# Turning the logits matmul round and giving half of the layernorm to GpSimd, in a kernel of attention and routed experts

## The chip, the cores and the metric

The kernel runs on one core of a Trainium2 chip. The metric is the device time of one execution in microseconds (us); less is better.

## The reference

x is (4, 1024, 256) in f32. One layernorm feeds two branches, and both are added to x:

```python
xn = _layernorm(x)                                  # no scale, no bias
# attention branch: 16 heads of 16, weights from the position alone, used as a convolution
z = softmax(einsum('bse,he->bsh', xn, W_A) * SCALING, axis=1)
roll[b, h, i, j] = z[b, (i - j) % S, h] if j <= i else 0
out = einsum('bhij,bjhd->bihd', roll, xn @ W_V.T) ; out = out @ W_O.T + b_O
# expert branch: 8 experts, the best 2 of each token
probs = softmax(xn @ router_w.T) ; vals, idx = top_k(probs, 2)
out = sum_e w_e * (gelu(xn @ w1[e].T) @ w2[e].T)    # H = 1024
```

Both branches begin with narrow products of xn: 16 columns for W_A and 8 for the router. The kernel has them side by side in one matrix w_cat of 256 x 32 (24 columns used).

## The kernel before, in words

The 4096 tokens are 32 tiles of 128 (NT), taken in 8 groups (NJ) of 4: group g holds the tokens 128 g to 128 g + 127 of each of the 4 batches. A pair is two tiles; there are 16 (NPAIR). Every engine has its own instruction stream, written out by hand, and the engines meet only at semaphores: `wait_ge(s, n)` holds the engine, and all that is queued behind, until s has reached n.

In the head, SyncE loads x group by group into `xw` (x_in[g]), and once a group is normalised writes it to the table `xn_table` in memory. VectorE (DVE) takes the statistics of each tile (`stats`, `aggr`, lines 766 and 770) and works out scale and shift for a group (`coefs`, 775 and 777) from the square root that ScalarE (ACT) takes (`std_of`, 414). ACT normalises all four tiles in place (`norm`, 420). TensorE turns each pair (`turn`, 554: four 128x128 transposes into a bank of PSUM, with the identity of `cf`), and ACT (428), for every fourth pair DVE (782), copies the turned pair into `xnT`. TensorE then multiplies (`logits`, 563): the turned x is stationary (128x128), and the 32 columns of w_cat move, so that the logits come out with tokens in the partitions, as the routing needs them. The halves of the logits are copied out by ACT (483) and DVE (797) into `lgz`. TensorE's stream is: 60 matmuls on constants before x is there (`busy`, 629), turns of the group g, logits of group g - 1, and so on, then the values (`values`, 576), with the turn of the logits back for the softmax over positions (`z_turn`, 593) between them.

GpSimd does little in the head: it starts the copy of x into out, in four pieces, each once two groups of x have landed (357), and later the gathers. After the logits, DVE works out the routing: the best two experts (from line 822), the mask, the gates, the ranks and the list of tokens for each expert. Then GpSimd gathers the tokens in the order of the list (361), TensorE turns the first sorted tile (`x_turn`, 621), does the first two convolutions (672), and goes into the loop over the tiles of 256 sorted tokens, each with two expert matmuls (714, 741 to 743), a part of the convolution and a part of the projection.

ACT's and TensorE's order in the head:

```python
            for g in range(NJ):                 # ACT
                for t in range(B * g, B * (g + 1)):
                    norm(t)
                if g + 1 < NJ:
                    std_of(g + 1)
                if g >= 1:
                    turned_in(2 * g - 2)
                    turned_in(2 * g - 1)
```

Of the kernel before, what the change touches and what calls it, by code (L numbers as in the profile page):

```python
# [10 lines left out]
ALU = mybir.AluOpType  # L11
ACT = mybir.ActivationFunctionType
AX = mybir.AxisListType

P = 128
B, S, D = 4, 1024, 256
# [4 lines left out]
NJ = S // P  # L21
# [37 lines left out]
def build(nc, x, wlz, wvT, woT, b_o, w1T, w2T, const_f, const_b, const_h, zeros, out):  # L59
# [7 lines left out]
    with ExitStack() as ctx:  # L67
# [129 lines left out]
        def sems(text):  # L197
            return [ctx.enter_context(nc.semaphore(n)) for n in text.split()]
# [7 lines left out]
        v3_moved, acc_out = sems("v3_moved acc_out")  # L206
        consts_done, zpad_done, stats_done, aggr_done, std_done, rstd_done, coef_done, xn_done = sems(
            "consts_done zpad_done stats_done aggr_done std_done rstd_done coef_done xn_done")
        tp_done, evac_act, evac_dve, lg_done, lgA_done, lgB_done, whi_done, wlo_done = sems(
            "tp_done evac_act evac_dve lg_done lgA_done lgB_done whi_done wlo_done")  # L210
        vmm_done, vhi_done, vneg_done, vlo_done = sems("vmm_done vhi_done vneg_done vlo_done")
        ztp_done, zmax_done, zneg_done, zexp_done, zrec_done, zhi_done, zsplit_done = sems(
            "ztp_done zmax_done zneg_done zexp_done zrec_done zhi_done zsplit_done")
        route, rsub_done, route_exp, mask_done, gates_done, cnt_done, order_done = sems(
# [66 lines left out]
        def _(sp):  # L281
# [12 lines left out]
            for g in range(NJ):  # L294
                sp.wait_ge(xn_done, B * (g + 1))
                sp.dma_start(xn_g[g, :, :, 0:D], xw[:, B * g:B * (g + 1), :]).then_inc(xn_out, 16)
# [55 lines left out]
        def _(pool):  # L352
            nc.gpsimd.memset(zhl[:, :, S:NZ], 0.0).then_inc(zpad_done, 1)
            for q in range(B):

                pool.wait_ge(x_in[2 * q + 1], 16)
                nc.gpsimd.dma_start(out_b[q], x_cp[q]).then_inc(x_out, 16)

# [52 lines left out]
        def _(a):  # L411
# [11 lines left out]
            def turned_in(i):  # L423
# [4 lines left out]
                nc.scalar.activation(xnT[:, i, :], ps_t[i % 4][:, :], ACT.Copy).then_inc(evac_act, 1)  # L428

            def v_hi(i):  # L430
                a.wait_ge(vmm_done, i + 1)
                b, j = i // 4, 2 * (i % 4)
                nc.scalar.activation(v_place(b)[:, 0, :, j:j + 2, :].rearrange("p h j d -> p j h d"),
                                     ps_v[i].rearrange("p (j h d) -> p j h d", j=2, h=NH),
                                     ACT.Copy).then_inc(vhi_done, 1)
# [36 lines left out]
            for g in range(NJ):  # L472
                for t in range(B * g, B * (g + 1)):
                    norm(t)
                if g + 1 < NJ:
                    std_of(g + 1)
                if g >= 1:
                    turned_in(2 * g - 2)
                    turned_in(2 * g - 1)
                if g == 6:  # L480

                    a.wait_ge(lg_done, NT // 2)
                    nc.scalar.activation(lgz[:, 0:NT // 2, :].rearrange("p t n -> p (t n)"), ps_lg[0][:, :],
                                         ACT.Copy).then_inc(lgA_done, 1)
            turned_in(NPAIR - 2)
            turned_in(NPAIR - 1)
            for i in range(NPAIR):
                v_hi(i)
# [57 lines left out]
        def _(pe):  # L546
            def turn(i):

                pe.wait_ge(xn_done, 2 * i + 2)
                if i >= 4:  # L550
                    evac_wait(pe, i - 4)
                for t in range(2):
                    for k in range(KD):
                        ins = nc.tensor.transpose(ps_t[i % 4][:, (2 * t + k) * P:(2 * t + k + 1) * P],
                                                  xw[:, 2 * i + t, k * P:(k + 1) * P], ident)
                ins.then_inc(tp_done, 1)

            def logits(i):
                evac_wait(pe, i)
                for t in (2 * i, 2 * i + 1):  # L560
                    to = ps_lg[t // (NT // 2)][:, t % (NT // 2) * NP:(t % (NT // 2) + 1) * NP]
                    for k in range(KD):
                        ins = nc.tensor.matmul(to, xnT[:, i, (2 * (t % 2) + k) * P:(2 * (t % 2) + k + 1) * P],  # L563
                                               wcat[:, k, :], start=(k == 0), stop=(k == KD - 1),
                                               skip_group_check=True)
                    ins.then_inc(lg_done, 1)

# [14 lines left out]
            def minus_hi(i):  # L582
# [4 lines left out]
                                 start=False, stop=True, skip_group_check=True).then_inc(vneg_done, 1)  # L587

            def z_turn():
                pe.wait_ge(lgA_done, 1)  # L590
                pe.wait_ge(lgB_done, 1)
                for j in range(NJ):
                    ins = nc.tensor.transpose(psz[:, j // 4, (j % 4) * P:(j % 4 + 1) * P],
                                              lgz[:, B * j:B * (j + 1), :].rearrange("p b n -> p (b n)"), ident)
                ins.then_inc(ztp_done, 1)

# [27 lines left out]

            def busy():

                pe.wait_ge(consts_done, 5)
                for _ in range(NWARM):
                    nc.tensor.matmul(psz[:, 0, 0:D], first_t[:, :, :].rearrange("p e t -> p (e t)")[:, 0:P],
                                     first_e[:, :, :].rearrange("p t e -> p (t e)"), start=True, stop=True,  # L630
                                     skip_group_check=True)

            busy()
            pe.wait_ge(cf_in, 16)
            for i in range(2):
                turn(i)
            pe.wait_ge(wcat_in, 16)
            for g in range(1, NJ):
                turn(2 * g)
                turn(2 * g + 1)  # L640
                logits(2 * g - 2)
                logits(2 * g - 1)
            logits(NPAIR - 2)
            logits(NPAIR - 1)
            pe.wait_ge(wv_in, 16)
            pe.wait_ge(cb_in, 16)
            for i in range(NPAIR):
                values(i)
                if i >= 1:
                    minus_hi(i - 1)  # L650
                if i == 1:
                    z_turn()
                if i == 3:
                    counts()
                if 0 <= i - 8 < NBLK:
                    list_block(i - 8)
                if i == NPAIR - 1:
                    x_turn(0)
# [97 lines left out]
        def _(v):  # L756
# [38 lines left out]

            v.wait_ge(lg_done, NT)
            nc.vector.tensor_copy(lgz[:, NT // 2:NT, :].rearrange("p t n -> p (t n)"), ps_lg[1][:, :]
# [40 lines left out]

            v.wait_ge(ztp_done, 1)
            nc.vector.tensor_reduce(zst[:, 0:1], psz[:, :, :].rearrange("p a n -> p (a n)"), AX.X,  # L840
# [220 lines left out]
```

## Time and profile before

| what | value |
|---|---|
| median of 3 runs | 567.94 us |
| lowest and highest of them | 554.43 and 570.7 us |
| the profiled execution: its own time | 554.94 us |
| its span, first to last instruction | 553.1 us |
| granted TensorE clock, mean | 0.992 |
| busy: TensorE, ACT, DVE, GpSimd | 534.7, 270.1, 257.7, 223.6 us |

The profile is of one execution. PE is TensorE's matmul, PEld its weight load, DVE VectorE, ACT ScalarE, POOL GpSimd, SP SyncE; a q behind a name is the engine's queue. A matmul in f32 shows as two instructions, so that the 8 of a group are 16 in the rows; a transpose shows as one. The granted clock is a share of full speed. Lines (L563) are those of the kernel.

### The profile page before, as it was taken

To read this page: it belongs to the slowest core of one execution; us is meant where nothing else is said; L and a number is where in the kernel's file an instruction comes from. 1 tells how busy PE (TensorE), PEld (TensorE's weight loads), DVE (VectorE), ACT (ScalarE), POOL (GpSimd) and SP (SyncE) were. 2 spreads that over 40 slices of the span, in tenths; PEclk is the share of its full clock that TensorE was granted. 3 is DMA by queue.
4 is the path that set the end of the run, shared out by engine and by line. 5 is a ranking of instruction groups with operands and counts; after the bars stand their busy time and mean duration, and the time that the engine had idled before them with its cause. 6 is when DMAs were issued, how large, how long until landed. Compare 5 with 4: busy or idle time off the path is not lost.

```text
span 553.1 us, 14890 instructions
## 1 busy us (share of the span) xinstructions
PE 534.7 (97%) x5602; PEld 479.2 (87%) x5602; DVE 257.7 (47%) x526; ACT 270.1 (49%) x497; POOL 223.6 (40%) x173
## 2 busy tenths in 40 slices
PE   7999979999999999999999999999999999999993
PEld 6888768888999999999899999999999988888993
DVE  5749834343444444444444444444444444434441
ACT  5946854555444444444444444444444454333450
POOL 1004131333444444362535354445443544555633
PEclk9989999999999999999999999999999999999998
DMA  9992789777567666775667676656666544434332
GB/s 305 407 283 28 257 298 294 201 199 205 126 179 164 163 153 174 217 175 150 163 167 175 153 184 152 176 145 181 157 170 147 105 80 92 66 59 64 60 50 41
DMA packets 56260, 90.82 MB, mean 164 GB/s; under 512 B 4464, under 2 KB 35056, under 8 KB 55856
## 3 DMA queue, kind: packets, MB, share of 16 engines
q1 hardware_dynamic: 38208, 62.66, 35.2%
q0 software_dynamic: 17984, 27.18, 28.1%
q8 instruction: 53, 0.87, 0.6%
q14 instruction: 15, 0.12, 0.1%
HBM read 71.04 MB, written 23.50 MB: 171 GB/s over the span
## 4 chain that ended last, share of the span: by engine, by line
PE 85%; DMA 9%; DVE 1%; issue 1%; ACT 1%; SPq 1%; POOL 1%; POOLq 0%; DVEq 0%; ACTq 0%
PE bank L714 29%; PE bank L741 10%; PE bank L742 10%; PE bank L743 10%; PE bank L672 9%; PE bank L696 5%; PE bank L576 3%; DMA x_normed<-x 3%; PE bank L621 2%; PE bank L563 2%; DMA toeplitz<-z_reversed 2%; DMA out<-attn_rows 2%; DMA out<-y,list 2%; PE bank L687 1%; DMA x_sorted<-xn_table,list 1%
## 5 line engine op out<-in xcount | busy, mean ns | idle before, releaser
L524 ACT ACTIVATE gelu<-bank 128x512 f32<-128x512 f32 x136 | 81.2, 597 | 222.3 <-PE bank L714 220.9
L382 POOL DMA_INDIRECT out<-y,list x68 | 112.3, 1651 | 180.8 <-DMA out<-attn_rows 92.7
L714 PE MATMUL bank<-xT_split,w1s 128*128 128x256 bf16 x1632 | 183.7, 273 | 1.1 <-issue 1.1
L714 PEld LDWEIGHTS bank<-xT_split,w1s 128*128 x1632 | 159.6, 98 | 19.7 <-issue 1.2
L974 DVE TENSOR_TENSOR gelu_lo<-gelu,gelu_hi 128x512 bf16<-128x512 f32 x136 | 94.2, 693 | 116.2 <-ACT gelu_hi L525 116.2
L742 PE MATMUL bank<-w2s,gelu_hi 128*128 x544 | 148.3, 273 | 0.0
L743 PE MATMUL bank<-w2s,gelu_lo 128*128 x544 | 148.3, 273 | 0.0
L741 PE MATMUL bank<-w2s,gelu_hi 128*128 x544 | 148.3, 273 | 0.0
L361 POOL DMA_INDIRECT x_sorted<-xn_table,list x72 | 80.9, 1124 | 47.0 <-issue 20.7
L991 DVE TENSOR_SCALAR y<-bank,gate 128x256 f32<-128x256 f32 x68 | 32.6, 483 | 105.0 <-PE bank L743 82.1
L525 ACT ACTIVATE gelu_hi<-bank 128x512 bf16<-128x512 f32 x136 | 80.5, 592 | 0.0
L672 PEld LDWEIGHTS bank<-v_split,toeplitz 128*128 128x128 bf16 x1536 | 59.7, 97 | 3.8 <-issue 2.2
L672 PE MATMUL bank<-v_split,toeplitz 128*128 128x128 bf16 (+7 forms) x1536 | 60.0, 195 | 2.3 <-ACT attn_conv L459 1.4
L742 PEld LDWEIGHTS bank<-w2s,gelu_hi 128*128 128x128 bf16 x544 | 53.2, 98 | 9.0
L741 PEld LDWEIGHTS bank<-w2s,gelu_hi 128*128 128x128 bf16 x544 | 53.3, 98 | 6.4
L743 PEld LDWEIGHTS bank<-w2s,gelu_lo 128*128 128x128 bf16 x544 | 53.2, 98 | 6.1
L395 POOL DMA_DIRECT2D out<-attn_rows x16 | 21.6, 1350 | 52.3 <-DVE attn_rows L968 49.9
L696 PE MATMUL bank<-w_o,attn_outT 128*128 128x256 f32 x128 | 34.1, 394 | 0.4 <-ACT attn_outT L516 0.4
L576 PE MATMUL bank<-w_v,xnT 128*128 128x256 f32 x128 | 32.2, 399 | 0.0
L459 ACT ACTIVATE attn_conv<-bank 128x256 f32<-128x256 f32 x32 | 20.7, 647 | 23.2 <-PE bank L672 22.7
L576 PEld LDWEIGHTS bank<-w_v,xnT 128*128 128x128 f32 x128 | 25.0, 199 | 4.2
L953 DVE TENSOR_TENSOR xT_split<-bank,xT_split 128x512 bf16<-128x512 f32 x35 | 24.0, 685 | 8.6 <-ACT xT_split L465 8.6
(115 smaller groups left out, 409.2 us busy)
## 6 DMA issues: line engine op xcount, KB each, us to landing
toeplitz<-z_reversed SPq DMA_DIRECT2D x32, 1024.0 KB, 6.8
w_stage<-w1T SPq DMA_DIRECT2D x16, 512.0 KB, 5.8
w_stage<-w2T SPq DMA_DIRECT2D x16, 512.0 KB, 5.6
x_normed<-x SPq DMA_DIRECT2D x8, 512.0 KB, 7.2
xn_table<-x_normed SPq DMA_DIRECT2D x8, 512.0 KB, 11.1
out<-attn_rows POOLq DMA_DIRECT2D x16, 256.0 KB
x_sorted<-xn_table,list POOLq DMA_INDIRECT x72, 3.2
out<-y,list POOLq DMA_INDIRECT x68
```

What stands on the lines that cost most here:

```text
L361: nc.gpsimd.indirect_dma_start(out=xs[:, n % 2, m, :], out_offset=None, in_=xn_dram[:, :], in_offset=bass.IndirectOffsetOnAxis(ap=idt[:, 2 ...
L382: nc.gpsimd.indirect_dma_start(out=out[:, :], out_offset=bass.IndirectOffsetOnAxis(ap=idt[:, 2 * n + m:2 * n + m + 1], axis=0), in_=y[:, m ...
L524: nc.scalar.activation(act[:, q % 2, :], ps_h[q][:, :], ACT.Gelu)
L525: nc.scalar.activation(gh[:, 2 * q:2 * q + 2, :].rearrange("p c n -> p (c n)"), ps_h[q][:, :], ACT.Gelu).then_inc(gelu_done, 1)
L576: ins = nc.tensor.matmul(ps_v[i][:, h * D:(h + 1) * D], xnT[:, t // 2, (2 * (t % 2) + k) * P:(2 * (t % 2) + k + 1) * P], wv[:, k, :], star ...
L672: ins = nc.tensor.matmul(ps_c[:, k:NJ, h * HD:(h + 1) * HD], tz[:, j % 2, h, tl, (NJ - 1 - k) * P:(NJ - k) * P], v, start=(k == 0 and tl + ...
L696: ins = nc.tensor.matmul(ps_o[o], aoT[:, o, c, :], wo[:, c, :], start=(c == 0), stop=(c == KD - 1))
L714: ins = nc.tensor.matmul(o, w1s[:, e, wl, k, c * P:(c + 1) * P], xT[:, xl, k, :], start=(k == 0 and wl + xl == 0), stop=(k == KD - 1 and w ...
L741: nc.tensor.matmul(ps_y[m], hi, w2s[:, e, c, D:2 * D], start=(c == 0), stop=False)
L742: nc.tensor.matmul(ps_y[m], hi, w2s[:, e, c, 0:D], start=False, stop=False)
L743: ins = nc.tensor.matmul(ps_y[m], lo, w2s[:, e, c, 0:D], start=False, stop=(c == KH - 1))
L974: nc.vector.tensor_tensor(gl[:, 2 * q:2 * q + 2, :].rearrange("p c n -> p (c n)"), act[:, q % 2, :], gh[:, 2 * q:2 * q + 2, :].rearrange(" ...
```

## The change

The logits are computed the other way round: w_cat is stationary and the turned x moves, 128 columns at a time. Batch b of a group writes to the partitions 32 b to 32 b + 31 of `psz`, so each product takes 32 of the array's 128 columns. The result has batch and head in the partitions, positions along the row, which is what the softmax over positions reads; `z_turn` goes. For the routing each half of it (four groups) is copied by ACT into `ez` (free at that time), turned by TensorE with 4 transposes into the bank where the logits stood before, and copied to `lgz` as before.

Of the four tiles of a group ACT normalises two and GpSimd the other two; a semaphore of its own (xnp_done) tells of the latter, and the turns of odd pairs and SyncE's writes of the table wait for it. The copies of x into out stand in GpSimd's stream behind the norms of groups 1, 3, 5 and 7, and wait for the load of that group. TensorE gets three further runs of 8 matmuls on constants: behind the turns of pairs 0, 1 and 2. DVE's reduction for the softmax waits for the last logits in place of the turn of z.

```diff
             for g in range(NJ):
-                sp.wait_ge(xn_done, B * (g + 1))
+                sp.wait_ge(xn_done, 2 * (g + 1))
+                sp.wait_ge(xnp_done, 2 * (g + 1))
                 sp.dma_start(xn_g[g, :, :, 0:D], xw[:, B * g:B * (g + 1), :]).then_inc(xn_out, 16)
...
-            for q in range(B):
-
-                pool.wait_ge(x_in[2 * q + 1], 16)
-                nc.gpsimd.dma_start(out_b[q], x_cp[q]).then_inc(x_out, 16)
+
+            def norm(t):
+                nc.gpsimd.tensor_scalar(xw[:, t, :], xw[:, t, :], rstd[:, t:t + 1], nmr[:, t:t + 1], ALU.mult,
+                                        ALU.add).then_inc(xnp_done, 1)
+
+            for g in range(NJ):
+                pool.wait_ge(coef_done, g + 1)
+                for t in range(B * g + 2, B * (g + 1)):
+                    norm(t)
+                if g % 2 == 1:
+
+                    pool.wait_ge(x_in[g], 16)
+                    nc.gpsimd.dma_start(out_b[g // 2], x_cp[g // 2]).then_inc(x_out, 16)
...
+            def logits_out(h):
+
+                a.wait_ge(lg_done, NJ // 2 * (h + 1))
+                nc.scalar.activation(ez[:, h * S // 2:(h + 1) * S // 2], psz[:, h, :], ACT.Copy).then_inc(lgT_done, 1)
...
             for g in range(NJ):
-                for t in range(B * g, B * (g + 1)):
+                for t in range(B * g, B * g + 2):
                     norm(t)
...
-                if g == 6:
-
-                    a.wait_ge(lg_done, NT // 2)
+                if g == 5:
+                    logits_out(0)
+                if g == 7:
+
+                    a.wait_ge(lgt_done, 1)
                     nc.scalar.activation(lgz[:, 0:NT // 2, :].rearrange("p t n -> p (t n)"), ps_lg[0][:, :],
                                          ACT.Copy).then_inc(lgA_done, 1)
             turned_in(NPAIR - 2)
             turned_in(NPAIR - 1)
+            logits_out(1)
...
-                pe.wait_ge(xn_done, 2 * i + 2)
+                if i % 2 == 0:
+                    pe.wait_ge(xn_done, i + 2)
+                else:
+                    pe.wait_ge(xnp_done, i + 1)
...
-            def logits(i):
-                evac_wait(pe, i)
-                for t in (2 * i, 2 * i + 1):
-                    to = ps_lg[t // (NT // 2)][:, t % (NT // 2) * NP:(t % (NT // 2) + 1) * NP]
-                    for k in range(KD):
-                        ins = nc.tensor.matmul(to, xnT[:, i, (2 * (t % 2) + k) * P:(2 * (t % 2) + k + 1) * P],
-                                               wcat[:, k, :], start=(k == 0), stop=(k == KD - 1),
-                                               skip_group_check=True)
-                    ins.then_inc(lg_done, 1)
+            def logits(g):
+
+                evac_wait(pe, 2 * g)
+                evac_wait(pe, 2 * g + 1)
+                for k in range(KD):
+                    for b in range(B):
+                        ins = nc.tensor.matmul(psz[NP * b:NP * (b + 1), g // 4, g % 4 * P:(g % 4 + 1) * P],
+                                               wcat[:, k, :],
+                                               xnT[:, 2 * g + b // 2, (2 * (b % 2) + k) * P:(2 * (b % 2) + k + 1) * P],
+                                               start=(k == 0), stop=(k == KD - 1), skip_group_check=True)
+                ins.then_inc(lg_done, 1)
+
+            def logits_turn(h):
+
+                pe.wait_ge(lgT_done, h + 1)
+                for j in range(NJ // 2):
+                    ins = nc.tensor.transpose(ps_lg[h][:, j * P:(j + 1) * P],
+                                              ez[:, (h * NJ // 2 + j) * P:(h * NJ // 2 + j + 1) * P], ident)
+                ins.then_inc(lgt_done, 1)
...
-            busy()
+            busy(NWARM)
             pe.wait_ge(cf_in, 16)
             for i in range(2):
                 turn(i)
+                busy(8)
             pe.wait_ge(wcat_in, 16)
             for g in range(1, NJ):
                 turn(2 * g)
+                if g == 1:
+                    busy(8)
                 turn(2 * g + 1)
-                logits(2 * g - 2)
-                logits(2 * g - 1)
-            logits(NPAIR - 2)
-            logits(NPAIR - 1)
+                logits(g - 1)
+                if g == 6:
+                    logits_turn(0)
+            logits(NJ - 1)
+            logits_turn(1)
...
-                if i == 1:
-                    z_turn()
...
-            v.wait_ge(lg_done, NT)
+            v.wait_ge(lgt_done, 2)
...
-            v.wait_ge(ztp_done, 1)
+            v.wait_ge(lg_done, NJ)
```

## Rows read from the trace of the kernel before

**Rows 1.** The page: busy time of TensorE, and its costliest group.

```profile
PE 534.7 (97%) x5602; PEld 479.2 (87%) x5602; DVE 257.7 (47%) x526; ACT 270.1 (49%) x497; POOL 223.6 (40%) x173
...
L714 PE MATMUL bank<-xT_split,w1s 128*128 128x256 bf16 x1632 | 183.7, 273 | 1.1 <-issue 1.1
```

**Rows 2.** The windows, head: length, busy us of each engine (instructions), clock, DMA.

```profile
1.60:5.00 3.40, 3.35 (x16) 2.41 (x17) 0.22 (x1) 0.65 (x2) 0.00 (x0) 1.00 0.95 277
5.00:8.40 3.40, 3.40 (x33) 3.02 (x31) 3.13 (x16) 0.78 (x2) 0.72 (x1) 1.00 1.08 343
...
24.00:28.00 4.00, 4.00 (x36) 3.76 (x35) 2.19 (x10) 4.00 (x10) 0.00 (x0) 1.00 0.69 278
28.00:32.00 4.00, 3.98 (x32) 3.37 (x32) 0.46 (x3) 4.00 (x11) 0.00 (x0) 1.00 0.90 281
...
35.20:39.20 4.00, 4.00 (x13) 3.23 (x13) 3.47 (x8) 0.60 (x1) 0.00 (x0) 0.57 1.11 352
```

**Rows 3.** Groups of instructions, 7 to 36 us (columns as on the page).

```profile
L420 ACT ACTIVATE x_normed<-x_normed,minus_mean_rstd,rstd 128x256 f32<-128x256 f32 x32 | 16.6, 591 | 0.9 <-DVE minus_mean_rstd L777 0.9
L563 PE MATMUL bank<-w_cat,xnT 128*128 128x32 f32 x128 | 15.6, 277 | 0.4 <-ACT xnT L428 0.4
...
L766 DVE BATCH_NORM_STATS2 stats<-x_normed 128x6 f32<-128x256 f32 x28 | 11.3, 406 | 1.4 <-DMA x_normed<-x 1.4
...
L428 ACT ACTIVATE xnT<-bank 128x512 f32<-128x512 f32 x12 | 6.5, 582 | 0.0
...
L782 DVE COPY xnT<-bank 128x512 f32<-128x512 f32 x4 | 2.7, 666 | 3.3 <-PE bank L554 3.3
...
L414 ACT ACTIVATE std<-mean_var,eps 128x4 f32<-128x4 f32 x8 | 2.3, 288 | 5.4 <-DVE mean_var L770 5.4
```

**Rows 4.** The chain that ended last, 0 to 45 us: start, length, what.

```profile
4.55 13.85 DMA x_normed<-x
...
31.84 3.58 PE bank L563 x32
35.42 5.22 PE bank L576 x16
...
40.86 0.87 PE bank L593 x8
41.73 1.73 PE bank L576 x8
```

**Rows 5.** The timeline, 0 to 36 us: start, length, instructions [idle before].

```profile
4.78 0.75 DVE L766 BATCH_NORM_STATS2 stats<-x_normed 128x6 f32<-128x256 f32 x2 [3.19 <-DMA x_normed<-x]
...
7.91 2.08 ACT L420 ACTIVATE x_normed<-x_normed,minus_mean_rstd,rstd 128x256 f32<-128x256 f32 x4 [0.44 <-DVE minus_mean_rstd L777]
...
9.85 1.04 PE L554 MATMUL bank<-const_f,x_normed 128*128 128x128 f32 x8
...
11.86 0.63 PE L554 MATMUL bank<-const_f,x_normed 128*128 128x128 f32 x4 [0.96 <-ACT x_normed L420]
...
22.63 0.16 DVE L777 SCALAR_TENSOR_TENSOR minus_mean_rstd<-mean_var,rstd 128x4 f32<-128x4 f32 x1
...
28.45 0.16 DVE L777 SCALAR_TENSOR_TENSOR minus_mean_rstd<-mean_var,rstd 128x4 f32<-128x4 f32 x1
28.58 0.58 ACT L483 ACTIVATE logits_z<-bank 128x512 f32<-128x512 f32 x1
...
35.46 0.69 DVE L797 COPY logits_z<-bank 128x512 f32<-128x512 f32 x1 [2.89 <-PE bank L563]
```

**Rows 6.** The timeline of GpSimd, 0 to 8 us.

```profile
0.76 0.31 POOL L353 MEMSET z_split<- 128x256 bf16 x1 [0.29 <-POOLq L1055]
6.91 0.72 POOL L357 DMA_DIRECT2D out<-x  x1 [5.84 <-DMA x_normed<-x]
```

**Rows 7.** The timeline of TensorE at the first sorted tile.

```profile
73.87 0.66 PE L621 MATMUL bank<-const_f,x_sorted 128*128 128x128 f32 x4 [1.22 <-DMA x_sorted<-xn_table,list]
```

More of the change, by code:

```diff
@@ L206, in build @@
         v3_moved, acc_out = sems("v3_moved acc_out")
[L207 to L210, printed above, removed]
+        consts_done, zpad_done, stats_done, aggr_done, std_done, rstd_done, coef_done, xn_done, xnp_done = sems(
+            "consts_done zpad_done stats_done aggr_done std_done rstd_done coef_done xn_done xnp_done")
+        tp_done, evac_act, evac_dve, lg_done, lgT_done, lgt_done, lgA_done, lgB_done, whi_done, wlo_done = sems(
+            "tp_done evac_act evac_dve lg_done lgT_done lgt_done lgA_done lgB_done whi_done wlo_done")
         vmm_done, vhi_done, vneg_done, vlo_done = sems("vmm_done vhi_done vneg_done vlo_done")
-        ztp_done, zmax_done, zneg_done, zexp_done, zrec_done, zhi_done, zsplit_done = sems(
-            "ztp_done zmax_done zneg_done zexp_done zrec_done zhi_done zsplit_done")
+        zmax_done, zneg_done, zexp_done, zrec_done, zhi_done, zsplit_done = sems(
+            "zmax_done zneg_done zexp_done zrec_done zhi_done zsplit_done")
         route, rsub_done, route_exp, mask_done, gates_done, cnt_done, order_done = sems(
@@ L587, in minus_hi @@
                                  start=False, stop=True, skip_group_check=True).then_inc(vneg_done, 1)
[L589 to L595, printed above, removed]
             def counts():
@@ L623, in x_turn, with busy @@
                 ins.then_inc(xtp_done, 1)
-            def busy():
+            def busy(count):
                 pe.wait_ge(consts_done, 5)
-                for _ in range(NWARM):
+                for _ in range(count):
                     nc.tensor.matmul(psz[:, 0, 0:D], first_t[:, :, :].rearrange("p e t -> p (e t)")[:, 0:P],
```

## The prediction

> **What bounds the kernel now.** I read the page first. TensorE is busy for 97% of the span [rows 1], so from the moment the tile loop runs without holes only TensorE's own work counts, and this change leaves that loop alone. What it touches is the head: layernorm, the turning of x, the logits, and the start of the routing. The windows come next: from 24 to 32 us ACT is busy for the whole of each 4 us stretch and TensorE almost as much, while DVE is at 2.19 and 0.46 us of 4 and GpSimd at nothing [rows 2]. Which of the two full engines sets the pace is answered by the groups of instructions of that stretch [rows 3]. A group g of four tiles costs ACT 4 norms at 16.6/32 = 0.52 us, one square root of 0.29 and 1.5 copies out of PSUM at 6.5/12 = 0.54, so 2.08 + 0.29 + 0.81 = 3.2 us. It costs TensorE 8 transposes (1.04 us where they stand together [rows 5]) and 16 logits instructions at 15.6/128 = 0.122 us, 1.95 us: 3.0 in all. DVE pays 4 x 0.41 for the statistics (the aggregations overlap them), about 0.35 for the coefficients and half a copy of 0.67: 2.3 us. So ACT at 3.2 leads, TensorE is right behind, and the chain goes through both. The coefficients of the sixth and the eighth group come at 22.63 and 28.45 us [rows 5], 2.9 us for a group. After the last group the chain is TensorE's: the last 32 logits instructions, then the values [rows 4].
>
> The routing on DVE starts with the copy of the second half of the logits at 35.46 [rows 5]. From there DVE's chain leads to the list, the gather and the turn of the first sorted tile, for which TensorE waited 1.22 us with nothing else to do [rows 7]. That wait matters: the head ends by DVE's chain, so the date to be forecast is 35.46, and what TensorE alone saves after it is only waited for at 73.87. I take it that each us on the first date is a us at the end: the stages behind are released by data from this chain, and from 73.87 on all follows.
>
> **The change part by part.** *Norms.* ACT loses 2 of 4 norms in a group, 1.04 us, and comes to 2.2 us. GpSimd gets 2 norms in a group, each 128x256 f32. The trace has no such instruction on GpSimd. Bounds from rows: its memset of 128x256 bf16 took 0.31 us [rows 6], ACT's norm 0.52, and I allow twice ACT's price, 1.04. I take 0.7, nearer to ACT's because it is the same work. Two are 1.4 us in a group, at 1.04 still 2.1: both under 2.3, so GpSimd sets nothing. It would have to reach 2.9/2 = 1.45 us for one to hold today's pace. DVE, which I leave unslowed, now leads among the three with 2.3.
>
> What the guidance says against this is on record: the Trainium skill, "GPSIMD Engine Reference", section 4.1 (Engine selection), tells one to put elementwise work on VectorE, though it calls one-input work "roughly line-rate". By the 1.8 cycles of 1.2 GHz for an element that its section 3.1 gives as the best case, one norm would take 0.38 us and dispatch, an estimate; no row here shows it, and the sum would stay the same.
>
> *The four out<-x copies* were queued on GpSimd as soon as their x had landed, the first at 6.91 us [rows 6]; now each stands behind the norms of its group, so the first goes out at about 11.9 and the others follow with their groups. Behind them on GpSimd stand the next norms, which lose the 0.72 us that such an issue took [rows 6], every second group. They are needed only in tile 0. The cost is nothing, and there is a gain: DVE was waiting for x until 18.4 (4.55 plus 13.85) [rows 4] while the copies shared the DMA engines. With the first copy 5 us later x comes sooner. From 4.78 [rows 5] to 18.4 five groups landed, 2.7 us each; the first copy alone is as many bytes as two groups, so without it in the way I expect less than 2.4.
>
> *Pace.* With DVE at 2.3 and some friction I take 2.4 us for a group. The first norm starts at 7.91 [rows 5], so the last coefficients come at 7.9 + 7 x 2.4 = 24.7 instead of 28.45.
>
> *Logits turned round.* 16 instructions in a group stay 16, but each now streams 128 columns of f32 over w_cat, into one quarter of the array's columns. The nearest row is the values matmul, 256 columns of f32: eight in 1.73 us [rows 4], 0.216 each, so 0.108 for 128. One after the other 16 take 1.73 us; today's price of 1.95 is the upper bound, as the weights are narrower. If all four quarters ran together it would be 4 x 0.108 = 0.43. Each f32 matmul is two instructions on the same quarter, and only neighbours b and b+1 can overlap as the loop is written, which gives half, 0.87. With a little for the change between full and narrow shapes I take L = 1.0 us, and keep 0.43 and 1.95 for the range.
>
> *Fillers.* Three times 8 matmuls of 128x256 bf16 at 183.7/1632 = 0.113 us [rows 1] are 2.7 us of TensorE. One idle time that they fill is the 0.96 us before 11.86 [rows 5]. The rest pushes TensorE back: from 9.9 us four turns at 0.52 and three fillers at 0.9 end at 14.7, then the first logits.
>
> *TensorE's sum.* 14.7 + L, six groups of 1.04 + L, the last logits L, and the turn of the first half 0.52 (four transposes): 21.5 + 8L. Then the new piece of the chain: ACT copies the half out (0.58 like the same copy today [rows 5], with 0.2 for the signal), TensorE turns it (0.52), with 0.2 for signals: 23.0 + 8L. With L = 1.0 DVE's copy starts at 31.0. The other bound is from the coefficients: last norms and turns 2.1 us after them, copy 0.8, logits 1.2, and 1.9 for copy, turn and signals as above: 24.7 + 6.0 = 30.7. The bounds are close together and each stage delays the other a little, so I take 31.2. The gain is 35.46 - 31.2 = 4.3 us.
>
> *ACT's copy of the turned first half and of the first logits* (0.58 each, at g = 5 and 7) adds one copy, hidden in ACT's slack of 0.1 to 1.0 us a group; uncovered it costs 0.6. *The old turn of z* (8 transposes, 0.87 us on the chain [rows 4]) goes. The maximum waits now for the last logits instead, long past when DVE comes to it. *The clock:* granted 0.57 from 35.2 to 39.2 [rows 2], behind a run of nothing but 32-column logits; the first 16 values instructions took 5.22 us instead of 2 x 1.73, so 1.8 us. Of the two levels, 1.2 and 2.4 GHz, that is the lower for most of the stretch. If it stays away, TensorE has 0.9 + 1.8 us in hand, but all of it ends in the wait before 73.87, so I count it as nothing.
>
> *Sum.* The profiled execution took 554.94 us with a span of 553.1. 554.94 - 4.3 = 550.6. The median shown, 567.94, lies 13 us above this execution, which agrees with the lowest of the three, 554.43. No row of the one trace shows where an execution spends those 13 us; compared with the median my time is 3% less, compared with its like 0.8% less.
>
> **The rivals.** *The quarters don't overlap (slower).* With 16 instructions in sequence TensorE leads: at L = 1.95 DVE's copy starts at 23.0 + 15.6 = 38.6, 3.1 us later than now, so 558.1. It decides from L = (35.46 - 23.0)/8 = 1.56. For it: a single f32 matmul already is a pair on the same quarter, and nothing in the trace overlaps. Against: the weights are a quarter as wide, and today's 0.122 us for 32 streamed columns shows loading, not streaming. The Trainium skill, "TensorE: Matmul & The Clock Gate", Part 3 (Packing small matmuls), says that a weight load overlaps running matmuls only if it goes to other rows, which here it never does. The same page reports 2.38 times for three column tiles, and no run here shows either.
>
> *Arrival of x or GpSimd sets the pace.* If x still comes every 2.7 us, or a norm on GpSimd takes 1.35, the group is 2.7: 7.9 + 18.9 + 6.0 = 32.8, a gain of 2.6, so 552.3. For it: the chain stood on the load of x until 18.4.
>
> *The clock falls inside the new head.* TensorE is idle more often between narrow matmuls. The first 16 filler matmuls took 3.35 us, the next 33 took 3.40 [rows 2], so that half speed is real even where the column says 1.00. A head wholly at the lower level pays the 1.04 and 1.0 us of each group twice: 8 x 2 = 16 us more against slack of 0.3 x 8, about 13, so 564. That is also what would explain the 13 us of the other two executions: the idle times before 11.86 could leave TensorE at the lower level. Then the fillers take that away, the kernel lands at my 551 each time, and against 568 it is 3% faster.
>
> *It does nothing.* The head is shorter but the list's chain or DMA takes the gain back (xn_table, const and copies still have to be moved): 554.9.
>
> **How the numbers follow.** Forecast 551 us, 0.5, within it 0.2 that the comparison is with an execution like the median, so that it shows as faster by over 2%. Quarters in sequence 0.15 (558). Pace by x or GpSimd 0.13 (552). Clock at the lower level in the head 0.14, of which half is slower than its like by over 2% (564 up). Nothing 0.08. Faster by over 2% comes to 0.24, slower by over 2% to 0.08, within 2% to 0.68; 2% is about what a measurement of this kernel can tell from no change. The range goes from 545 (L = 0.43, pace 2.0, and 1.8 of the clock given back) to 563, which takes in the sequence case and most of the clock case.
>
> **What would show it.** In the trace of the changed kernel: coefficients of the last group near 24.7; 16 narrow matmuls in 1.0 us; a GpSimd norm of 0.7; DVE's copy of the logits at 31.2 instead of 35.46; TensorE waiting more than 1.22 us before the first sorted tile is turned; granted clock at 1.00 up to 40 us. It is wrong if a group's logits take over 1.56 us, if the tile loop starts at the same time though the logits come sooner, or if the clock is down between 12 and 30 us.

## The result and the profile after

The changed kernel takes 550.9 us, median of 12 runs (550.14 to 553.42). The kernel before took 568.28 us in as many runs: four lie between 554.14 and 555.88, eight between 567.94 and 570.7, and the ratio, 0.9937 with an interval of [0.9913, 0.9961], leaves such long executions out, so 0.6% less. The changed kernel has no long execution. The profiled one took 552.17 us with a span of 549.8.

The page of the changed kernel, first the busy times, then the granted clock and the DMA share in 40 slices (answers to [rows 1]):

```profile
PE 525.7 (96%) x5626; PEld 469.3 (85%) x5626; DVE 257.2 (47%) x526; ACT 263.7 (48%) x483; POOL 231.3 (42%) x189
...
PEclk9999999999999999999999999999999999999998
DMA  9984878776566666766667676676766454444332
```

TensorE has 9 us less to do than in [rows 1], and the span lost only 3.3: the rest was work under cover. The windows of the head (columns as in [rows 2]):

```profile
16.00:20.00 4.00, 2.80 (x44) 1.83 (x42) 3.93 (x20) 3.88 (x9) 2.69 (x5) 1.00 1.04 402
20.00:24.00 4.00, 2.98 (x41) 2.27 (x43) 3.93 (x22) 3.60 (x9) 2.31 (x5) 1.00 1.22 442
24.00:28.00 4.00, 3.27 (x51) 2.64 (x45) 0.95 (x4) 4.00 (x10) 1.91 (x4) 1.00 1.19 440
...
31.00:35.00 4.00, 4.00 (x22) 3.44 (x20) 3.47 (x8) 0.88 (x2) 0.00 (x0) 1.00 1.04 395
```

TensorE is no longer full, and DVE is from 16 to 24 us, at 3.93 of 4. ACT is still busy for 3.6 to 4.0 us of each 4. The groups from 7 to 36 us, against [rows 3]:

```profile
L575 PE MATMUL bank<-const_f,x_normed 128*128 128x128 f32 x64 | 8.9, 277 | 2.0 <-ACT x_normed L430 2.0
L357 POOL TENSOR_SCALAR x_normed<-x_normed,rstd,minus_mean_rstd 128x256 f32<-128x256 f32 x16 | 8.8, 555 | 15.4 <-DVE minus_mean_rstd L802 15.4
L430 ACT ACTIVATE x_normed<-x_normed,minus_mean_rstd,rstd 128x256 f32<-128x256 f32 x16 | 8.7, 595 | 0.9 <-DVE minus_mean_rstd L802 0.9
...
L585 PE MATMUL bank<-xnT,w_cat 128*32 128x128 f32 x128 | 5.1, 278 | 1.5 <-ACT xnT L438 1.2 <-DVE xnT L807 0.3
```

A norm costs GpSimd 8.8/16 = 0.55 us, as much as it costs ACT. The 128 logits instructions take 5.1 us of TensorE instead of 15.6. The timeline, against [rows 5, 6]:

```profile
7.76 0.43 DVE L791 BATCH_NORM_STATS2 stats<-x_normed 128x6 f32<-128x256 f32 x1 [1.55 <-DMA x_normed<-x]
...
8.85 0.16 DVE L802 SCALAR_TENSOR_TENSOR minus_mean_rstd<-mean_var,rstd 128x4 f32<-128x4 f32 x1
...
9.12 1.10 POOL L357 TENSOR_SCALAR x_normed<-x_normed,rstd,minus_mean_rstd 128x256 f32<-128x256 f32 x2 [8.05 <-DVE minus_mean_rstd L802]
...
12.09 0.75 POOL L367 DMA_DIRECT2D out<-x  x1
...
14.87 0.69 DVE L807 COPY xnT<-bank 128x512 f32<-128x512 f32 x1 [1.17 <-PE bank L575]
...
18.49 0.16 DVE L802 SCALAR_TENSOR_TENSOR minus_mean_rstd<-mean_var,rstd 128x4 f32<-128x4 f32 x1
...
21.03 0.16 DVE L802 SCALAR_TENSOR_TENSOR minus_mean_rstd<-mean_var,rstd 128x4 f32<-128x4 f32 x1
...
25.59 0.16 DVE L802 SCALAR_TENSOR_TENSOR minus_mean_rstd<-mean_var,rstd 128x4 f32<-128x4 f32 x1
...
26.24 0.64 PE L585 MATMUL bank<-xnT,w_cat 128*32 128x128 f32 x16
...
29.92 0.60 ACT L443 ACTIVATE z_exp<-bank 128x512 f32<-128x512 f32 x1 [1.10 <-PE bank L585]
...
30.57 0.66 PE L595 MATMUL bank<-const_f,z_exp 128*128 128x128 f32 x4 [0.71 <-ACT z_exp L443]
...
31.06 3.62 PE L607 MATMUL bank<-w_v,xnT 128*128 128x256 f32 x16
31.26 0.69 DVE L822 COPY logits_z<-bank 128x512 f32<-128x512 f32 x1 [2.19 <-PE bank L595]
```

Five things are to be seen. The last coefficients come at 25.59 instead of 28.45, though the first came 1.1 us later (x of the second group landed late in this execution). Groups are mostly 1.94 us apart without DVE's copy of a turned pair and 2.54 with it, which is DVE's own work (18.49 to 21.03 is one with it). The first such copy, at 14.87, stands 1.17 us behind a turn that the fillers have put off, and that group takes 3.82 us. From the last coefficients it is 5.67 us to the copy of the logits at 31.26; before it was 7.01. And the first 16 values instructions take 3.62 us, at the full clock. What DVE's chain brought, TensorE passes on when it turns the first sorted tile, at 69.89 instead of 73.87 [rows 7], after a wait that is now 1.62 us long:

```profile
69.89 0.66 PE L644 MATMUL bank<-const_f,x_sorted 128*128 128x128 f32 x4 [1.62 <-DMA x_sorted<-xn_table,list]
```

### The profile page after: what moved, and what is told of

It is laid out like the page before. It is cut to its first block, busy times and chain, and to the rows that moved or that the text cites. A ratio compares the mean times of both kernels' runs of the same rounds, so it can differ in the third digit from the quotient of the medians.

```text
span 549.8 us, 14957 instructions
## 1 busy us (share of the span) xinstructions
PE 525.7 (96%) x5626; PEld 469.3 (85%) x5626; DVE 257.2 (47%) x526; ACT 263.7 (48%) x483; POOL 231.3 (42%) x189
## 3 DMA queue, kind: packets, MB, share of 16 engines
q1 hardware_dynamic: 38208, 62.66, 35.5%
## 4 chain that ended last, share of the span: by engine, by line
PE 80%; DMA 7%; DVE 7%; ACT 2%; issue 2%; POOL 1%; SPq 0%; DVEq 0%; POOLq 0%; ACTq 0%
PE bank L739 30%; PE bank L768 10%; PE bank L766 10%; PE bank L767 10%; PE bank L697 9%; PE bank L721 5%; PE bank L644 2%; DMA toeplitz<-z_reversed 2%; DMA out<-y,list 2%; DMA out<-attn_rows 2%; PE bank L712 1%; DMA x_sorted<-xn_table,list 1%; DMA x_normed<-x 1%; DVE stats L791 1%; PE bank L575 1%
## 5 line engine op out<-in xcount | busy, mean ns | idle before, releaser
L371 POOL DMA_INDIRECT x_sorted<-xn_table,list x72 | 78.8, 1095 | 47.5 <-issue 20.7
L607 PE MATMUL bank<-w_v,xnT 128*128 128x256 f32 x128 | 30.5, 382 | 0.0
L607 PEld LDWEIGHTS bank<-w_v,xnT 128*128 128x128 f32 x128 | 23.9, 190 | 3.8
```

Of the source, the lines that this page charges most:

```text
L371: nc.gpsimd.indirect_dma_start(out=xs[:, n % 2, m, :], out_offset=None, in_=xn_dram[:, :], in_offset=bass.IndirectOffsetOnAxis(ap=idt[:, 2 ...
L607: ins = nc.tensor.matmul(ps_v[i][:, h * D:(h + 1) * D], xnT[:, t // 2, (2 * (t % 2) + k) * P:(2 * (t % 2) + k + 1) * P], wv[:, k, :], star ...
```

## The experiments

In each, "the copy" is DVE's copy of the second half of the logits (31.26 above, 35.46 in [rows 5]); ratios are taken as above. Code is shown in part, with ... where lines are left out.

**What the long executions are** (e1, e2, e3).

> The kernel before, unchanged, to see in which state its executions differ. Theory A (TensorE's clock is at the lower level in the head in the long executions): the executions near 568 us show a mean granted clock of about 0.95 (28 us at half level of 568), those near 554 us 0.99. Theory B (a wait in the tile loop, a transfer that comes late): mean clock above 0.98 in both.

Measured: six of 12 between 565.30 and 571.09 us at a mean clock of 0.961 to 0.971, six between 553.53 and 557.91 at 0.990 to 0.997. So a long execution is one in which TensorE's clock is down for a time.

```diff
             for i in range(2):
                 turn(i)
+                busy(8)
...
                 turn(2 * g)
+                if g == 1:
+                    busy(8)
```

> The kernel before with the change's three runs of 8 filler matmuls alone. Theory A: the long executions are gone, all near 555 us (554 plus at most 1.5 for the fillers on TensorE). Theory B: still two of three near 568 us.

Measured: ratio 1.002 [1.0002, 1.0037]; five of 13 between 566.15 and 568.88 at a clock of 0.967 to 0.972. The fillers don't remove the long executions. The profile of this run is of a long one, so it shows where the time goes. First the windows, then TensorE's timeline:

```profile
18.00:21.00 3.00, 2.68 (x24) 2.45 (x24) 1.91 (x10) 2.58 (x7) 0.49 (x1) 1.00 1.13 374
21.00:24.00 3.00, 2.99 (x24) 2.58 (x23) 2.41 (x12) 3.00 (x8) 0.49 (x1) 0.86 1.23 454
24.00:36.00 12.00, 12.00 (x59) 12.00 (x59) 3.29 (x16) 9.07 (x20) 0.00 (x0) 0.50 1.00 337
36.00:48.00 12.00, 12.00 (x52) 11.55 (x52) 2.86 (x6) 0.60 (x1) 0.00 (x0) 0.50 0.46 147
48.00:51.00 3.00, 3.00 (x9) 2.40 (x9) 2.79 (x7) 0.60 (x1) 0.00 (x0) 0.59 0.00 0
51.00:54.00 3.00, 3.00 (x19) 2.61 (x18) 2.90 (x5) 2.33 (x3) 0.00 (x0) 1.00 0.00 0
```

```profile
20.43 1.97 PE L563 MATMUL bank<-w_cat,xnT 128*128 128x32 f32 x16 [0.32 <-ACT xnT L428]
22.24 1.53 PE L554 MATMUL bank<-const_f,x_normed 128*128 128x128 f32 x8
23.57 3.60 PE L563 MATMUL bank<-w_cat,xnT 128*128 128x32 f32 x16
26.99 1.95 PE L554 MATMUL bank<-const_f,x_normed 128*128 128x128 f32 x8
...
38.75 6.87 PE L563 MATMUL bank<-w_cat,xnT 128*128 128x32 f32 x32
45.44 6.17 PE L576 MATMUL bank<-w_v,xnT 128*128 128x256 f32 x16
```

The clock falls from 1.00 to 0.50 at about 23 us and stays there up to about 50, although TensorE is busy without a gap. Sixteen narrow logits instructions take 3.60 and then 3.46 us for 1.97, eight transposes 1.95 for 1.07; the clock comes back only within the values, which start at 45.44. DVE's copy of the logits starts at 45.66, 10.2 us later than in [rows 5]; this execution, at 566.76, is 11.6 us longer than the shortest of its kernel (555.17).

What makes the clock fall is not shown. TensorE's last wait before the fall is the 0.32 us at 20.43, but waits alone don't decide it. In the profiled execution of the kernel before, a short one, the clock falls too (the 0.57 of [rows 2]), but only at about 36 us, 16 us after the last wait that TensorE's timeline names. First this wait, then the window of the fall:

```profile
19.80 1.97 PE L563 MATMUL bank<-w_cat,xnT 128*128 128x32 f32 x16 [0.39 <-ACT xnT L428]
```

```profile
34.00:36.00 2.00, 2.00 (x16) 1.95 (x16) 0.54 (x1) 0.00 (x0) 0.00 (x0) 0.94 1.10 331
```

And the changed kernel, whose TensorE has 1.2 us of idle time in the four from 16 us, keeps 1.00 through its whole head. In the short execution that e1 has a profile of, of the same kernel with waits alike, the clock stays at 1.00 up to 54 us. So short and long executions of the old head differ, in these three profiles, in when the clock falls and whether it does.

The reverse: the changed kernel without its fillers.

> The changed kernel without the three runs of filler matmuls. Theory A: some executions 10 to 14 us longer than 550, at a lower mean clock. Theory B (the shape of the logits or the earlier head removes them, not the fillers): all near 550, perhaps 1 us less as the fillers are gone.

```profile
8.35 0.16 DVE L799 SCALAR_TENSOR_TENSOR minus_mean_rstd<-mean_var,rstd 128x4 f32<-128x4 f32 x1
...
23.82 0.16 DVE L799 SCALAR_TENSOR_TENSOR minus_mean_rstd<-mean_var,rstd 128x4 f32<-128x4 f32 x1
...
29.49 0.69 DVE L819 COPY logits_z<-bank 128x512 f32<-128x512 f32 x1 [2.19 <-PE bank L595]
```

Measured: 549.87 us, 0.9909 [0.9884, 0.9935], none of six long. The fillers aren't needed against long executions, and they cost: the copy starts at 29.49 instead of 31.26. Of these 1.8 us 0.5 is x, which landed earlier (first coefficients at 8.35 instead of 8.85), and the rest the wait before 14.87, which is gone.

**Which part carries the gain** (e5, e6, e11, e13 to e15). In e5 the kernel before gets the norms on GpSimd and the copies of x behind them, and nothing else.

> The kernel before with the norms split between ACT and GpSimd (and the copies of x behind them) alone; logits with x stationary, z_turn and no fillers as before. ACT falls to 2.2 us a group, but TensorE keeps 1.04 + 1.95 = 3.0: the copy of the second half of the logits starts at about 34.5 instead of 35.5, 1 us less in all, within 0.5% of the kernel before. Theory A1 (the run of narrow, load-bound logits lets the clock fall and keeps it down): long executions near 567 at a mean clock of 0.96 to 0.97 remain, about two in five. Theory A2 (they are gone because the head is shorter or the copies of x come later): none.

```profile
24.27 0.16 DVE L790 SCALAR_TENSOR_TENSOR minus_mean_rstd<-mean_var,rstd 128x4 f32<-128x4 f32 x1
...
31.64 0.69 DVE L810 COPY logits_z<-bank 128x512 f32<-128x512 f32 x1 [2.80 <-PE bank L576]
```

Measured: 552.08 us, 0.9929 [0.9902, 0.9956], none of six long; the copy at 31.64. The whole gain of the change as far as the intervals tell, without the turned-round logits, and nearly four times what was expected (the copy 3.8 us earlier instead of 1). Once it turns x, TensorE has not one wait in this head and takes 2.61 us a group, from start to start: 0.91 for 8 transposes and 1.71 for 16 narrow matmuls. Their rows give 1.07 and 1.87 as lengths, 2.94 together. So rows that follow each other overlap, and the prediction's 3.0 us was a sum of such lengths.

e6 is the other half: norms and copies of x as before, logits turned round, no fillers.

> The changed kernel with all norms on ACT and the copies of x where they were, and without the fillers: the turned-round logits alone. ACT stays at 3.2 us a group, so the last coefficients stay near 28.5 and the copy of the logits starts near 34: 1 to 1.5 us less than before in the short executions. A1: no long executions. A2: long ones at a clock of 0.97 remain.

Measured: 556.1 us, 0.9995 [0.9977, 1.0013]; the copy at 35.48. None of 12 was long, where the kernel before was long in 10 of the 19 executions measured beside e5 to e8. Alone, the turned-round logits save nothing against a short execution. The windows of its profile show what they do instead:

```profile
20.00:22.40 2.40, 1.30 (x20) 0.82 (x20) 2.12 (x9) 2.40 (x6) 0.00 (x0) 1.00 1.07 357
22.40:26.30 3.90, 3.80 (x28) 2.72 (x28) 2.83 (x15) 3.90 (x11) 0.49 (x1) 0.56 1.12 429
26.30:30.00 3.70, 2.50 (x41) 1.62 (x40) 1.26 (x6) 3.70 (x9) 0.00 (x0) 1.00 0.94 358
```

The clock falls here as well (0.56 from 22.4 to 26.3), but it comes back within the head, about four us later.

e11: as e3, but with the copies of x ahead of the norms on GpSimd.

```diff
             for g in range(NJ):
+                if g % 2 == 1:
...
+                    pool.wait_ge(x_in[g], 16)
+                    nc.gpsimd.dma_start(out_b[g // 2], x_cp[g // 2]).then_inc(x_out, 16)
                 pool.wait_ge(coef_done, g + 1)
                 for t in range(B * g + 2, B * (g + 1)):
                     norm(t)
-                if g % 2 == 1:
...
-                    pool.wait_ge(x_in[g], 16)
-                    nc.gpsimd.dma_start(out_b[g // 2], x_cp[g // 2]).then_inc(x_out, 16)
```

> The changed kernel without fillers, with the copies of x into out back ahead of the norms on GpSimd, so that each starts as soon as its x has landed. If the later copies gave part of the gain (x lands sooner), the groups 2 to 5 wait for x and the last coefficients come 1 to 2 us later than 23.8: 551 to 552. If not: 549.9, as without the fillers.

```profile
22.74 0.43 DVE L788 BATCH_NORM_STATS2 stats<-x_normed 128x6 f32<-128x256 f32 x1 [1.66 <-DMA x_normed<-x]
...
26.44 0.16 DVE L799 SCALAR_TENSOR_TENSOR minus_mean_rstd<-mean_var,rstd 128x4 f32<-128x4 f32 x1
...
34.51 0.69 DVE L819 COPY logits_z<-bank 128x512 f32<-128x512 f32 x1 [2.19 <-PE bank L595]
```

Measured: 554.46 us (550.80 to 555.88), 0.9974 [0.9937, 1.0012]. DVE waited 1.66 us for the x of the last group at 22.74, TensorE stood idle for 2.16 us before 24.70, and the clock fell: the next two times 16 logits took 1.08 us each instead of 0.64, and only those at 31.52 were at full speed again. The copy came at 34.51. More than expected, since in this execution, the slowest of the six, the late x came with a fall of the clock.

On the side of the kernel before the norms' split and the copies' date had been moved together. e13 moves the date alone:

```diff
-            for q in range(B):
...
-                pool.wait_ge(x_in[2 * q + 1], 16)
...
+            for g in range(1, NJ, 2):
+                pool.wait_ge(coef_done, g + 1)
+                pool.wait_ge(xn_done, B * g + 2)
+                pool.wait_ge(x_in[g], 16)
...
```

> The kernel before with the copies of x into out held back until half of the norms of groups 1, 3, 5 and 7 are done, and nothing else changed: all norms on ACT, logits with x stationary. Theory C1 (the gain is ACT's lighter load, the copies' date decides only once ACT is out of the way): ACT still takes 3.2 us a group, the copy of the logits starts at 35.5, nothing gained in the short executions, and long ones at a mean clock of 0.96 to 0.97 remain. Theory C2 (the later copies are the gain): the copy of the logits at 33 or earlier, 2 us or more less.

Measured: 1.0012 [0.9989, 1.0035]; the copy at 35.08. The date alone gains nothing against short executions. Two of 12 were long (568.96 and 569.16 at 0.962), where the kernel before was long in 19 of the 29 executions measured beside e13 to e15; why the share is smaller is open.

> The changed kernel without fillers, with all norms on ACT but the copies of x late: the turned-round logits and the late copies, without GpSimd's share. C1: ACT at 3.2 us a group, the copy of the logits near 35, 555 to 556, no long ones. C2: 551 to 552.

Measured: 556.22 us, 1.0021 [0.9994, 1.0048], none of 12 long; the copy at 34.86.

> The kernel before with the norms split, but the copies of x ahead of the norms on GpSimd. C1 with x as the next limit: x comes late for the last groups, the copy of the logits at 33 to 35.5, 553 to 556; as TensorE then waits in the head, the clock falls in some executions and the old logits don't raise it: some near 566. If it takes the late copies only to keep DVE fed and not the clock: no long ones.

Measured: median 555.03 us, spread from 550.09 to 560.52. The slowest three (559.65 to 560.52) have a mean clock of 0.977 to 0.980, something between the two kinds; without them the ratio is 0.9973 [0.9933, 1.0013]. The profiled one (551.08) has the copy at 32.15, and in it DVE waits 1.03 us for the x of the last group. So C1 holds: the split takes ACT off the path, and once it is off, the date of the copies decides whether DVE gets its x in time. The 33 to 35.5 us expected for the copy were not seen in the one execution with a profile.

**What holds the clock** (e7, e8, e9): the head is made to start at the lower level, by leaving out the 60 warm-up matmuls (and the fillers in e8).

> The kernel before without its 60 warm-up matmuls, so that TensorE's clock is at the lower level when the turns and logits begin. A1: nothing in the old head raises it, every execution is long: first 16 narrow logits instructions in 3.5 us, clock 0.5 until the values, mean clock 0.95, 568 to 572 us, no short one. If turns and narrow logits do raise the clock: most executions 554 to 557.

```profile
42.12 1.95 PE L554 MATMUL bank<-const_f,x_normed 128*128 128x128 f32 x8
43.86 6.88 PE L563 MATMUL bank<-w_cat,xnT 128*128 128x32 f32 x32
```

Measured: 571.61 us (570.89 to 572.29), 1.0274 [1.0233, 1.0314], all four alike. 16 narrow instructions take 3.46 us to the end. The granted clock of these executions reads 0.994 or 0.995: the column shows a fall, not a start at the lower level, as with the first fillers in [rows 2].

> The changed kernel without warm-up matmuls and without fillers: the head starts at the lower level. If the turned-round logits raise the clock by themselves: it is at 1.00 by the third or fourth group, time 550 to 553. If they only don't let it fall: clock 0.5 to the values; the groups then cost TensorE 2.1 + 0.9 = 3.0 us instead of 1.5, so the logits come about 4 us later, 554 to 557, at a mean clock of 0.96 to 0.97.

```profile
11.49 1.94 PE L575 MATMUL bank<-const_f,x_normed 128*128 128x128 f32 x8 [0.22 <-ACT x_normed L430]
13.36 1.08 PE L585 MATMUL bank<-xnT,w_cat 128*32 128x128 f32 x16
14.37 1.09 PE L575 MATMUL bank<-const_f,x_normed 128*128 128x128 f32 x8
15.44 0.65 PE L585 MATMUL bank<-xnT,w_cat 128*32 128x128 f32 x16
```

Measured: 550.6 us, 0.9901 [0.9867, 0.9935]. The turns, which start at 9.34, run at half speed, the first logits take 1.08 us, and from 14.4 us on everything is at full speed. The 60 warm-up matmuls, too, are of no measurable use to the changed kernel.

> The norms split between ACT and GpSimd alone, as in the run before, but without the 60 warm-up matmuls. If the split only keeps the clock from falling (TensorE has no idle time in the head), a head that starts at the lower level stays there until the values: 16 narrow logits instructions in 3.5 us, about 5 us a group on TensorE, the copy of the logits at about 50, 570 us. If the split also lets the clock rise: near 552.

Measured: two executions, 551.20 and 572.11 us. The profiled one is the long one, with 3.46 us for 16 narrow logits up to the values, the copy at 49.81. Of the other there is only the time, by which its clock must have risen early. So with the old logits the clock can stay down for the whole head even without a wait; what lets it rise in the other execution stays open.

**The price of the turned-round logits** (e4, e10).

```diff
-                for k in range(KD):
-                    for b in range(B):
+                for b in range(B):
+                    for k in range(KD):
```

> The changed kernel with the two loops of the logits exchanged (batch outside, k inside), so that four instructions follow each other on the same quarter of the array before the next quarter comes. If the quarters overlap only between neighbours the 16 instructions take about 1.4 us instead of 0.64; if overlap comes from something else (short weight loads alone) they stay near 0.64. The whole: within 1.5 us of the changed kernel in both cases, as TensorE waits in the head.

Measured: 16 instructions in 0.67 us instead of 0.64; 551.72 us, 0.994 [0.9923, 0.9957]. The order within a group makes no difference.

> The changed kernel without fillers, with the logits of each quarter done four times in a row (16 instructions on one quarter, then the next; the last of the four counts, so the values are the same). If the 0.04 us of one instruction comes from different quarters running side by side, one quarter's 16 take 16 x 0.108 = 1.7 us and the group's 64 about 6.9. If it is the price of one instruction wherever it goes, the 64 take 2.6 us.

```profile
20.49 5.96 PE L585 MATMUL bank<-xnT,w_cat 128*32 128x128 f32 x64
```

Measured: 5.96 us for the group's 64, expected were 6.9 or 2.6 (TensorE is the bound, 589.42 us in all). One instruction costs 5.96/64 = 0.093 us when 16 in a row go to one quarter, 0.67/16 = 0.042 when 4 do (e4), and 0.64/16 = 0.040 as the changed kernel has them. So it isn't the price of one instruction wherever it goes, and different quarters running side by side is the reading that fits: four on one quarter don't hold up the next quarter, sixteen do. One thing besides differs in e10 and was not separated: its 16 write the same place of the bank four times over.

**A better version** (e12): no fillers, one norm on ACT (the first lines below) and three on GpSimd, and ACT copies all turned pairs but the last, so that DVE's copies go (the last lines).

```diff
-                for t in range(B * g, B * g + 2):
+                for t in range(B * g, B * g + 1):
...
-                if t % NJ == NJ - 1 and t > NJ:
-                    turned_in(4 * (t // NJ) - 1)
```

> A version meant to be better: no fillers, three of four norms on GpSimd (1.65 us a group), one on ACT, and ACT makes all copies of turned pairs but the last (0.55 + 0.3 + 1.06 = 1.9 us), so that DVE keeps only its 1.94 us of statistics and coefficients in a group. The last coefficients at 8.4 + 7 x 1.95 = 22.1 instead of 23.8, 1.5 us less in all: 548.4. If x lands too slowly for 1.95 us a group, or ACT is late with the copies: 549 to 550.

```profile
22.18 0.16 DVE L798 SCALAR_TENSOR_TENSOR minus_mean_rstd<-mean_var,rstd 128x4 f32<-128x4 f32 x1
...
28.08 0.69 DVE L816 COPY logits_z<-bank 128x512 f32<-128x512 f32 x1 [2.19 <-PE bank L594]
```

Measured: 549.53 us (548.18 to 550.58), 0.9895 [0.9868, 0.9922]. The head does what was expected, with the last coefficients at 22.18 and the copy at 28.08, 1.4 us ahead of e3. Its ratio and that of e3 can't be told apart.

## Why the prediction was right and wrong

*The number.* 551 was forecast and 550.9 came. But the number came as 554.94 less 4.3 us, 0.8% against an execution of its own kind, and there 0.6% was measured. Against the median of the kernel before, 568, the same 551 makes 3%; most of this is not the work that the prediction added up, but the long executions, for which it had no term.

*The step that failed* is the one that set the 13 us between the profiled execution and the median aside ("no row of the one trace shows where an execution spends those 13 us"). They were the larger part of the matter. Over all runs here the kernel before was long in 50 of 96, and six of 12 in e1; no kernel with turned-round logits was, in 67. What they showed in its place: in a long execution TensorE's clock is at the lower level for most of the head, and the copy of the logits comes 10 us later (e2). The rival that named this mechanism was right about the place and nearly about the size (13 us), and wrong about the cure: "the fillers take that away". e2 and e3 refute it. With the old turns and narrow logits the clock stayed down to the values once it was down (e2, all four of e7, the profiled one of e9), while in heads with the turned-round logits it was back after 3 to 7 us (e6, e8, e11). Splitting the norms alone also left no long execution, but in only six (e5). Why the clock falls, and why it comes back with the one form of the logits and not with the other, no run shows. The rival's slower side, the clock falling in the new head, didn't come about in the profiled execution, at 1.00 up to 40 us; the mean clock of one other (0.987 at 553.19 us) leaves room for a short fall like that of e6 (0.991).

*What bounds the kernel:* right in that ACT led (e6, e13: nothing moves while it does 4 norms). Wrong in TensorE's 3.0 us a group: it added the lengths of rows that overlap, and e5 measured 2.61 from start to start. ACT's 3.2 came the same way, and its groups were only 2.9 us apart [rows 5]. By the mistake on TensorE the turned-round logits seemed necessary for the gain of 4 us, and they are not.

*Norms:* 0.55 us on GpSimd for 0.7. *Pace:* 2.39 us in the mean for 2.4, but by luck: without the fillers it is (23.82 - 8.35)/7 = 2.21 (e3), and the wait that they cause makes up the rest. *L:* 0.64 us for 1.0. So the quarters overlap more than the prediction's neighbour with neighbour. This was the mis-sized term: the sum 23.0 + 8L would have given 28.1, and the bound through the coefficients (30.7) stands alone. It became 25.59 + 5.67 = 31.26, with 31.2 forecast. That this fits so well is luck. Against the bound of 30.7 the late x (1.1 us) and the fillers' wait (1.2) were missing, the pace without that wait was faster (1.3 over seven groups) and the way from the last coefficients was 0.3 us shorter; what is left is about the half us that the prediction had added on top. The Trainium skill's rule that a weight load overlaps running matmuls only if it goes to other rows ("TensorE: Matmul & The Clock Gate", Part 3) isn't borne out for these column quarters: 0.040 us for an instruction is less than the 0.093 of one quarter. Whether loads or the matmuls themselves run side by side no run separates.

*Fillers,* which the bound through the coefficients left out, cost about 1.3 us at the copy of the logits (e3). *Copies of x:* the cost of nothing was right, the gain understood too small: without the later date the x of the last group is late and most of the change's gain is gone (e11).

*From the copy to the end.* 4.2 us there became 4.0 at the first sorted tile and 3.3 of the span, and 2.8 of the profiled time. The profiled executions spent 1.8 us outside the span before and 2.4 after; those of the kernels with two norms a group on GpSimd spend 1.9 to 2.4, those with none 1.7 to 1.9, but e12 with three 1.8 to 1.9, so the cause stays open. So does the 0.7 us between the sorted tile and the end; the spans of the changed kernel's runs differ by 2.9 us among themselves.

## What to carry to other kernels

When the runs of a kernel fall into two groups, first find out what the upper group is: the mean granted clock of each run said it here at once, and it was four times as much as the change's own gain. A clock that is low from the start doesn't show there (e7); look at the price of one known instruction too. A TensorE stage of transposes and narrow matmuls may not bring a fallen clock back; the same products with 128 columns moving did here, and a burst of fillers ahead of the stage changed nothing. Before a second engine is blamed for a stage, take its price from start to start of its rows in a stretch without waits, not from the sum of their lengths.

## What the runs showed of the hardware

- With a TensorE busy without a gap the clock stayed at the lower level for the 22 us from 23 to the values (e2) and for 37 us, from 13.8 to the values at 50.6 (e7), on transposes of 128x128 f32 and matmuls with 32 columns of f32 moving. With 128 columns moving over 32 columns of weights it was back after 3 to 7 us (e6, e8, e11).
- The granted clock doesn't show a start at the lower level (0.995 in e7, with every instruction at half speed).
- A GpSimd tensor_scalar of 128x256 f32 with two operands from columns takes 0.55 us, beside a busy DVE (two in 1.10 us at 9.12) and beside an idle one (the same at 25.85).
- 128x128 f32 matmuls with 32 columns of weights: 0.040 us each over the four quarters, 0.093 with 16 in a row on one.
